# Router columns in the projection's load, the weights' low part on VectorE, and an earlier last scatter

## The edit

- The router's 8 columns come in the same load as the projection's weights, and ScalarE copies them in place. GpSimd's first work waits for that load alone.
- The low part of the weights is subtracted on VectorE instead of GpSimd; VectorE takes the third and fourth quarter's statistics later.
- GpSimd adds the output bias to X (8 additions of 128x512) after its part of the filter's bias and after the first 16 spreads, instead of ahead of both.
- TensorE does `expert_gates` and `counts` at the end of its slot.
- For the last quarter the ranks, counts and tables move ahead by up to three slots, and its scatter starts at slot 64 instead of 66. The tables are cut in four parts instead of three.

```diff
@@ -89,11 +89,13 @@
...
 SLOTS = PAIR0 + NP + 2
-SCATTER_FROM = (30, 42, 54, 66)
+SCATTER_FROM = (30, 42, 54, 64)
 ROWS_FROM = 54
...
 COUNT_BANK = (3, 3, 5, 5)
-COUNT_AT = (16, 16, 17, 16)
+COUNT_AT = (16, 16, 17, 14)
+RANK_AT = ((12, 14, 15),) * 3 + ((12, 13, 13),)
+TABLE_AT = ((19, 20, 21, 21),) * 3 + ((16, 17, 18, 19),)
 ARENA_WORDS = 53000
...
@@ -111,7 +113,7 @@
...
 def hyena_moe_program(nc, x, w_inT, conv_rows, peT, w1T, b1, w2b, fdec, fbias, w_outT, b_out,
-                      rout_w, rout_b, gate0, up0, down0, wqkv, bkv, bq, wo, bo, w_a, w_at, w_b, w_up, w_dn,
+                      rout_b, gate0, up0, down0, wqkv, bkv, bq, wo, bo, w_a, w_at, w_b, w_up, w_dn,
                       dft_f, dft_i, turn_f, turn_i, negt, ident, before, heads, edges,
...
@@ -214,7 +216,7 @@
...
         CBB = view(rB + 7 * OD, OD)
-        WIN = view(rH + 3712, OD)
+        WIN = view(rH + 3704, OD + E0)
         ROWS, ONE_ROW = view(rG, 5, OD, parts=1), view(rG + 5 * OD, P, parts=1)
...
@@ -736,20 +738,18 @@
...
 
-            pool.wait_ge(ld_res, 32)
+            pool.wait_ge(ld_res, 16)
             for d in range(3):
                 pool.wait_ge(spread_in, d + 1)
-                nc.gpsimd.tensor_tensor(out=tap(WRES, d), in0=WIN, in1=CWB[:, d, :], op=ALU.mult).then_inc(pool_chain, 1)
+                nc.gpsimd.tensor_tensor(out=tap(WRES, d), in0=WIN[:, 0:OD], in1=CWB[:, d, :], op=ALU.mult).then_inc(pool_chain, 1)
                 done[0] += 1
             root(0)
-            pool.wait_ge(wres_hi, 1)
-            nc.gpsimd.tensor_tensor(out=WRESL, in0=WRES, in1=WRESH.bitcast(F32), op=ALU.subtract).then_inc(wres_lo, 1)
             root(1)
...
             root(2)
-            pool.wait_ge(spread_in, 5)
+            pool.wait_ge(spread_in, 6)
             link(nc.gpsimd.tensor_tensor(out=bias, in0=bias, in1=BINB, op=ALU.mult))
...
@@ -765,17 +765,17 @@
...
 
+            for j in range(0, NI // 2, 2):
+                pool.wait_ge(h_dec, j + 1)
+                filter_bias(nc.gpsimd, j).then_inc(h_ready[0], 1)
+
+            pool.wait_ge(s1_mm, NI)
             pool.wait_ge(ln_xn[0], normed_by(0, NCH))
...
             ins.then_inc(bout_in, 1)
-
-
-            for j in range(0, NI // 2, 2):
-                pool.wait_ge(h_dec, j + 1)
-                filter_bias(nc.gpsimd, j).then_inc(h_ready[0], 1)
 
...
@@ -881,8 +881,7 @@
...
             act.dma_start(ROWS, conv_rows.rearrange("(u k) o -> u k o", u=1)).then_inc(ld_taps, 16)
-            for dst, src in ((WIN, w_inT), (WRES[:, 3 * OD:3 * OD + E0], rout_w)):
-                act.dma_start(dst, src).then_inc(ld_res, 16)
+            act.dma_start(WIN, w_inT).then_inc(ld_res, 16)
 
...
@@ -896,11 +895,19 @@
...
 
-            for n, to in enumerate((CWB[:, 0, :], CWB[:, 1, :], CWB[:, 2, :], BINB, CBB)):
+            def spread_out(n):
                 act.wait_ge(spread_mm, n + 1)
-                nc.scalar.activation(to, PS[(0, 1, 2, 3, 7)[n]][:, 0:OD], ACT.Copy).then_inc(spread_in, 1)
+                nc.scalar.activation((CWB[:, 0, :], CWB[:, 1, :], CWB[:, 2, :], BINB, CBB)[n],
+                                     PS[(0, 1, 2, 3, 7)[n]][:, 0:OD], ACT.Copy).then_inc(spread_in, 1)
+
+            for n in range(4):
+                spread_out(n)
+            act.wait_ge(ld_res, 16)
+            nc.scalar.activation(WRES[:, 3 * OD:3 * OD + E0], WIN[:, OD:OD + E0], ACT.Copy).then_inc(spread_in, 1)
+            act.wait_ge(spread_in, 5)
             act.wait_ge(pool_chain, 3)
             nc.scalar.activation(WRESH, WRES, ACT.Copy).then_inc(wres_hi, 1)
+            spread_out(4)
             normalise0(1)
...
@@ -1219,11 +1226,13 @@
...
             normalise0(0)
-            statistics(2)
+            dve.wait_ge(wres_hi, 1)
+            nc.vector.tensor_tensor(out=WRESL, in0=WRES, in1=WRESH.bitcast(F32), op=ALU.subtract).then_inc(wres_lo, 1)
+            means(1)
+            normalise0(1)
             transposed_lo(0)
             transposed_lo(1)
-            means(1)
-            normalise0(1)
+            statistics(2)
             statistics(3)
...
@@ -1473,6 +1482,7 @@
...
                     link(nc.vector.tensor_reduce(out=BLOCK_ROWF[:, 0:n], in_=STEPPED[:, 0:n], axis=AX.X, op=ALU.add))
+                if part == 3:
                     link(nc.vector.scalar_tensor_tensor(out=BLOCK_ROWF[:, 0:n], in0=NUMBER[:, 0:n], scalar=float(P),
...
@@ -1646,14 +1656,14 @@
...
                         norm_sum(TPC * c + t)
-                for part, at in enumerate((12, 14, 15)):
-                    bt = odd_due(slot, at)
-                    if bt is not None:
-                        rank(bt, part)
-                for part in range(3):
-                    bt = odd_due(slot, 19 + part)
-                    if bt is not None:
-                        tables(bt, part)
+                for bt in range(NBT):
+                    for part, at in enumerate(RANK_AT[bt]):
+                        if odd_due(slot, at) == bt:
+                            rank(bt, part)
+                for bt in range(NBT):
+                    for part, at in enumerate(TABLE_AT[bt]):
+                        if odd_due(slot, at) == bt:
+                            tables(bt, part)
                 if i in WEIGH_AT:
...
@@ -1719,7 +1729,7 @@
...
             pe.wait_ge(ld_ident, 16)
-            pe.wait_ge(spread_in, 5)
+            pe.wait_ge(spread_in, 6)
             turn_chunk(0)
...
@@ -2110,10 +2120,6 @@
...
                     turn_normed(c)
-                for t in range(TPC):
-                    c = due(slot, 7 + t)
-                    if c is not None:
-                        expert_gates(TPC * c + t)
                 for h in range(2):
...
@@ -2121,9 +2127,6 @@
...
                     queries(c)
-                for bt, at in enumerate(COUNT_AT):
-                    if odd_due(slot, at) == bt:
-                        counts(bt)
                 if 1 <= i <= NP:
...
@@ -2132,6 +2135,13 @@
...
                     attention_step(n, step)
+                for t in range(TPC):
+                    c = due(slot, 7 + t)
+                    if c is not None:
+                        expert_gates(TPC * c + t)
+                for bt, at in enumerate(COUNT_AT):
+                    if odd_due(slot, at) == bt:
+                        counts(bt)
 
...
```

More of the change, by code:

```diff
@@ L2184 @@
     arrays = {
-        "x": g("u").reshape(B, P, NI, D).transpose(1, 0, 2, 3).reshape(P, T, D), "w_inT": g("w_in").T, "conv_rows": np.concatenate([g("conv_w").T, g("b_in")[None], g("conv_b")[None]]),
+        "x": g("u").reshape(B, P, NI, D).transpose(1, 0, 2, 3).reshape(P, T, D), "w_inT": np.concatenate([g("w_in").T, f("router_w")], axis=1), "conv_rows": np.concatenate([g("conv_w").T, g("b_in")[None], g("conv_b")[None]]),
         "peT": c["peT"], "w1T": g("w1").T, "b1": g("b1")[:, None], "w2b": np.concatenate([g("w2").T, g("b2")[None]]),
         "fdec": g("filt_decay").reshape(-1), "fbias": g("filt_bias").reshape(-1), "w_outT": g("w_out").T,
-        "b_out": g("b_out"), "rout_w": f("router_w"), "rout_b": f("router_bias").reshape(1),
+        "b_out": g("b_out"), "rout_b": f("router_bias").reshape(1),
         "gate0": np.concatenate([pairs(f("gate_w")), f("s_gate_w").reshape(D, 2, P)], axis=1),
```

## The computation

```python
xn = layernorm(x)
# layer 0: hyena operator (projection, 3-tap convolution, two long FFT convolutions with gates)
res = depthwise_conv3(xn @ w_in.T + b_in)           # 3 * 128 channels
v, gates = res[last], res[first two]
for n in range(2):
    v = irfft(rfft(v) * rfft(h[n])) * gates[n]       # h[n] from a small sine network
# ... and a soft mixture: 8 experts of width 64, the 4 with the largest softmax(xn @ router_w)
x = x + v @ w_out.T + b_out + sum_top4(weight * expert(xn)) + shared_expert(xn)
xn = layernorm(x)
# layer 1: linear attention with 16 heads, and 8 experts of width 256, 2 per token
gate_hidden = xn @ W_A.T                             # per expert, 64 wide
scores = sqrt(sum(gate_hidden ** 2)); top 2, softmax of the two
y = (silu(gate_hidden @ W_B.T) * (xn @ W_up.T)) @ W_down.T
x = x + linear_attention(xn) + sum_top2(weight * y)
```

## Baseline

| what | value |
|---|---|
| time, median of 3 runs | 650.4 us (650.07 to 652.51) |
| the profiled execution's own time, and its span | 651.89 us, 650.1 us |
| TensorE, VectorE busy | 578.5 us (89%), 411.3 us (63%) |
| ScalarE, GpSimd busy | 308.2 us (47%), 302.5 us (47%) |
| scatter of `expert_rows`, GpSimd, 64 DMAs | 63.7 us, 995 ns each |
| scatter of `result_rows`, GpSimd, 71 DMAs | 68.6 us, 966 ns each |
| load of `in_w_inT`, from issue to landing | 5.4 us |
| load of `in_rout_w`, from issue to landing | 6.9 us |

### One profiled run, no edit

The page is one execution under the profiler, slowest core; times in us unless marked ns, Lnnn a source line. Parts: engine busy times, 40 slices in busy tenths (PEclk is TensorE's granted clock), DMA queues, the critical chain, the costliest instruction groups (busy, mean ns, idle before and its releaser), DMA issues.

```text
span 650.1 us, 11488 instructions
## 1 busy us (share of the span) xinstructions
PE 578.5 (89%) x3698; PEld 513.3 (79%) x3698; DVE 411.3 (63%) x1089; ACT 308.2 (47%) x566; POOL 302.5 (47%) x297
## 2 busy tenths in 40 slices
PE   4889999999999999999999899998879896799850
PEld 1868998989988899878888798787668685688740
DVE  5885997505432344234455888898868687476776
ACT  3570216465643566244465764765664632354320
POOL 4870020006520455246432468668457577775450
PEclk9997999999999999999999999999999899799995
DMA  6341059999999530233222224203223221332517
GB/s 213 128 210 50 1 162 150 154 151 149 152 153 148 168 122 0 66 76 93 86 83 80 53 77 120 73 23 102 66 60 84 67 67 53 103 87 67 175 38 258
DMA packets 80465, 67.71 MB, mean 104 GB/s; under 512 B 7109, under 2 KB 73222, under 8 KB 79607
## 3 DMA queue, kind: packets, MB, share of 16 engines
q1 hardware_dynamic: 75798, 57.85, 42.4%
q0 software_dynamic: 4320, 8.92, 4.0%
q10 hardware_dynamic: 290, 0.21, 0.1%
HBM read 34.05 MB, written 32.91 MB: 103 GB/s over the span
## 4 chain that ended last, share of the span: by engine, by line
PE 56%; DVE 13%; issue 12%; POOL 11%; ACT 4%; DMA 3%; POOLq 0%; SPq 0%; ACTq 0%; DVEq 0%
PE banks L1681 7%; PE banks L1683 7%; PE banks L1682 7%; PE banks L1792 6%; POOL expert_rows L818 4%; PE banks L1811 4%; PE banks L1899 3%; PE banks L1781 3%; PE banks L2052 2%; PE banks L1766 2%; PE banks L1767 2%; PE banks L1802 2%; POOL arena L848 2%; PE banks L2037 1%; DMA arena<-result_rows 1%
## 5 line engine op out<-in xcount | busy, mean ns | idle before, releaser
L833 POOL DMA_INDIRECT result_rows<-arena x71 | 68.6, 966 | 37.4 <-DVE arena L1555 19.2
L818 POOL DMA_INDIRECT expert_rows<-arena x64 | 63.7, 995 | 26.0 <-issue 17.5
L848 POOL TENSOR_TENSOR arena<-arena 128x512 f32<-128x512 f32 x32 | 42.8, 1338 | 65.1 <-DVE arena L1515 65.0
L1365 DVE TENSOR_TENSOR arena<-banks,arena 128x512 f32<-128x512 f32 x64 | 41.2, 686 | 49.8 <-PE banks L1792 49.2
L788 POOL TENSOR_TENSOR arena<-arena 128x256 f32<-128x256 f32 x32 | 23.3, 728 | 87.0 <-DVE arena L1365 86.8
L1515 DVE TENSOR_TENSOR arena<-banks,arena 128x512 f32<-128x512 f32 x48 | 33.1, 689 | 46.9 <-PE banks L1683 39.6
L1899 PEld LDWEIGHTS banks<-arena 128*128 128x128 f32 x384 | 49.0, 191 | 7.5 <-POOL arena L848 4.0
L1899 PE MATMUL banks<-arena 128*128 128x128 f32 x384 | 51.4, 277 | 2.9 <-POOL arena L848 2.3
L1792 PE MATMUL banks<-arena 128*128 128x128 f32 x384 | 50.9, 276 | 0.7 <-ACT arena L944 0.7
L1093 ACT ACTIVATE arena<-banks 128x512 f32<-128x512 f32 x48 | 28.7, 599 | 47.4 <-PE banks L1683 47.1
L1792 PEld LDWEIGHTS banks<-arena 128*128 128x128 f32 x384 | 46.6, 192 | 1.5 <-ACT arena L944 1.5
(11 more groups left out here) (277 smaller groups left out, 1673.6 us busy)
## 6 DMA issues: line engine op xcount, KB each, us to landing
expert_rows<-arena SPq DMA_DIRECT2D x12, 1430.0 KB, 28.7
arena<-expert_weights SPq DMA_DIRECT2D x64, 128.0 KB, 3.4
arena<-expert_rows SPq DMA_DIRECT2D x71, 65.0 KB
arena<-result_rows SPq DMA_DIRECT2D x8, 512.0 KB, 6.2
arena<-in_x SPq DMA_DIRECT2D x4, 512.0 KB, 7.1
arena<-in_dft_f SPq DMA_DIRECT2D x1, 2048.0 KB, 11.3
normed_hi<-xnt_hi SPq DMA_DIRECT2D x1, 2048.0 KB, 6.7
normed_lo<-xnt_lo SPq DMA_DIRECT2D x1, 2048.0 KB, 11.1
```

The lines of the kernel that those rows point to most:

```text
L818: pool.indirect_dma_start(out=xrows, out_offset=bass.IndirectOffsetOnAxis(ap=SLOT[:, k, t:t + 1], axis=0), in_=XNF[:, t, :], in_offset=Non ...
L833: pool.indirect_dma_start(out=yrows, out_offset=bass.IndirectOffsetOnAxis(ap=DEST[:, i, n:n + 1], axis=0), in_=YB[:, i % YBUFS, n, :], in_ ...
L848: nc.gpsimd.tensor_tensor(out=AM0[slot % 2], in0=AM0[slot % 2], in1=WB0[:, m, :], op=ALU.mult).then_inc(weighted, 1)
L1365: ins = nc.vector.tensor_tensor(out=dst[:, q % 2], in0=xs, in1=h, op=ALU.mult)
```

## Forecast, written ahead of the run

The prediction took TensorE to bound the kernel nearly everywhere, with gains only where it stands still or runs at the lower clock: 3, 6 and 10 us, 19 us off, less 2 us taken back, giving 633.5 us (627 to 641).

## On the chip

Change in run time: -2.4%.

The changed kernel takes 635.57 us (median of 4 runs, 633.51 to 636.34) beside 650.24 us for the kernel before in the same runs (647.89 to 652.51). The ratio is 0.976, with a 95% interval of 0.973 to 0.979. Its profiled span is 634.2 us, against 650.1 us.

A forecast was written before the change was run, and what follows sets the result against it.

The forecast's parts named there:

- The main cause, and the largest step: From 545 to 560 us, ranking sooner and scattering ahead of six results ends pair 20's wait and lower clock: 10 us gained.
- The second gain: From 40 to 50 us, moving GpSimd's bias additions away shortens VectorE's shifted copies, so TensorE neither stops nor slows: 6 us gained.
- The start: Before the first projection, moving the low part's subtraction off GpSimd and its earlier start let the projection begin 3 us earlier.
- Scores at the end of the slots should change little: In TensorE's slots, moving the scores to the end was expected to change little; no size in us was given.
- VectorE's crowding: In slots that were already full, the moved ranks and tables crowd VectorE: 2 us taken back from the gains.

## Afterwards

### Why the prediction was right in its sum, and where its steps missed

The forecast was 633.5 us (627 to 641), faster, from 19 us of gains less 2 us; the measured time is 635.57 us, 14.7 us below the kernel before. In what follows, the lead is how much earlier TensorE starts the same work than in the kernel before.

**The main cause, and the largest step, held.** The step said that ranking two slots sooner and scattering ahead of six results removes TensorE's wait for the last quarter's rows and the lower clock behind it, worth 10 us. In the traces TensorE's lead grows from 4.62 us at pair 19 to 15.52 at pair 22, so 10.9 us: 9.4 by pair 20, where it had waited 5.48 us for the rows, and 1.5 by pair 22. With that schedule alone put back the kernel took 646.26 us, 10.7 us more. GpSimd issues one scatter every 1.26 us; 16 of them and the six results ahead of them are 28 us in one queue, and the rows reached TensorE too late. With only the scatter's slot put back the kernel took 644.81 us, and in its trace the lead grew by 4.3 us there. So the scatter's place in the queue is worth 6.6 us in the traces and the early ranks about 5; the times with the ranks early and late (644.81 and 646.26 us) overlap, so the ranks' part rests on the traces of two executions.

**The second gain held, and its cause is shown.** The step gave 6 us for moving GpSimd's output-bias additions away from VectorE's shifted copies; between the first projection and the filter the lead grows by 5.47 us. The eight copies took 6.5 us beside the additions and take 1.2 us alone. TensorE no longer runs dry (7.21 of 10 us busy before, 10.00 of 10 now), and its clock stays at 1.00 for the next 36 us instead of 0.91. With the additions put back alone the kernel took 641.58 us, 6.0 us more. In that run's trace the head start from the projection was lost as well by the filter (85.87 us, against 86.05 in the kernel before), so these two gains do not simply add.

**The start was sized 1 us too large.** The forecast was 3 us, the traces show 1.97. It counted the contention that the change takes away (VectorE's negated mean from 2.59 to 0.15 us) and missed what moves into its place: with the low part gone from GpSimd, its bias sums start sooner and fall beside VectorE's second negated mean and normalisations, which took 0.97 and 1.85 us instead of 0.15 and 1.11. With GpSimd held back there the projection started at 16.17 us instead of 18.17, of which about 0.4 us was there before that point.

**"Scores at the end of the slots should change little" was wrong.** From slot 30 to slot 46 the lead falls from 7.54 to 3.60 us. TensorE's slot has a wait for GpSimd's weighted product of layer 0's experts, which can be late where GpSimd has scatters to issue. The scores used to run ahead of that wait; now they come behind it. The wait in slot 33 grew from 1.23 to 1.87 us, and in the changed kernel the clock fell behind it (0.94 over 27 us). The same move alone in the kernel before made it slower: 657.6 against 652.75 us, ratio 1.0079 (1.0043 to 1.0114). Undoing it in the changed kernel kept the lead at 8.5 us through those slots. But the move also gives something back: from slot 46 to pair 8 TensorE takes 52.05 us in the kernel before and 52.47 us in the changed kernel with the scores put back, and 49.91 to 49.95 us in all six traces with the scores at the end. In the changed kernel's trace the move so costs 3.9 us and returns 2.1. Undoing it moved the time only to 635.02 us from 635.57, which the spread of the executions does not tell apart. Why the second stretch is shorter was not looked into.

**VectorE's crowding was seen, at about half the size.** The forecast took back 2 us because the ranks and tables crowd VectorE. The lead falls from 5.74 us at pair 8 to 4.62 at pair 19, 1.1 us; with the schedule put back it goes from 7.68 to 7.46. From pair 13 to 19 TensorE takes 26.98 us with the early ranks, and waits there 1.10 and 1.45 us for VectorE; the kernel before takes 26.18 us, with waits of 0.71 and 0.54. But with the early ranks and GpSimd's additions put back no lead was lost between pairs 8 and 19, so the 1.1 us is not a firm figure.

**That the sum came so close is in part luck.** By the traces the gains are 1.97, 5.47, 10.9 and 0.4 us at the end, 18.7 together, where 19 were forecast. The losses are 1.7 us between the filter and pair 8, nearly all from the scores, and 1.1 us from pair 8 to 19. That makes 15.9 us between the spans. The forecast's loss of 2 us came near the 2.8 us found, but over half of these come from the step that was put at "little".

### What to carry to other kernels

Look for the places where the tensor engine stands still and add the stretch at the lower clock behind each; small work of a side engine placed beside another engine's copies, or a queue of scatters that starts two slots late, can cost more there than its busy time suggests. When work is moved out of one collision, look at what now starts earlier and collides next. And before work is moved behind a wait on the same engine, ask whether it was what filled that wait; then look at the stretches behind as well, since a move can cost in one and give back in another.

### What the runs showed of the hardware that was not expected

- A small operation of VectorE can pay the whole length of a GpSimd instruction beside it: in the kernel before, a 128x4 negated mean took 2.59 us beside a 2.61 us subtraction that had started 0.05 us earlier. The same operation at 20.51 us took 0.15 us in the middle of a power of 128x8 that lasted from 19.54 us for 1.67 us. In these rows it matters what GpSimd runs, not only whether it is busy.
- Evictions did not suffer: VectorE's 128x384 sum of a PSUM bank took 0.56 us at 40.53 us in the kernel before, beside the output-bias additions, and 0.56 us at 39.03 us in the changed kernel, beside nothing. The SBUF copies behind them differed by 1.30 against 0.22 us.
- The clock is part of the spread between executions of one kernel: with the bias additions put back, executions of 646.7 us had a mean clock of 0.968 and those of 641.2 to 641.8 us one of 0.973 to 0.977. A wait of 1.87 us in slot 33 was followed by a lower clock in the changed kernel (0.94 over 27 us); the same wait with the last quarter's schedule put back was not (1.00 over 27 us), nor was one of 1.24 us with the scores put back. So the same wait in the same slot did not always cost the same.
